# Indirect transfers of a routed feed-forward kernel, issued tile by tile at set units of TensorE's program

### What does this kernel compute?

```python
# layer 0: xf is x as 8192 x 256, tf the sequence's cond row for each token
shared = silu(xf @ w1) * (xf @ w3) @ w2                     # 256 -> 512 -> 256
s = sigmoid(concat([xf, tf]) @ router_W)                    # 8 experts
topk_idx = top_k(s + router_bias, 2)
gates = s_sel / (sum(s_sel) + 1e-9)
y_e = gelu(xf @ W1e[e]) @ W2e[e]                            # 256 -> 256 -> 256 per expert
x = x + (shared + sum over chosen e of gate_e * y_e) / 3
# layer 1: h starts as cond; z_t is x[:, t]
gate = sigmoid(h @ Wh.T + z_t @ Wz.T + b)
h = tanh(h * (1 - alpha) + gate * z_t)                      # 256 steps in order
x = x + all h
```

### Which lines change?

GpSimd walks through the units as the other engines do. A table gives for each tile of the scatter and of the gather the unit in which its two transfers are issued; before the first transfer of a unit GpSimd waits until TensorE has done the up matmuls of the unit before (s_up). Within a unit the sections are taken in rising order, in each the scatter and then the gather. The section's waits and its fence stay, ahead of its first tile. The scatter of section 1 gets units 7, 7, 8, 9, 9, 10, 11, 11, 12, 13, 13, 14; the gather of section 0 gets units 14, 14, 15, 15, 16, 17, 18, 19; the gather of section 5 gets 146, 146, 147, 147, 148, 149, 150, 151. The tables PE_AT, ACT_AT and DVE_AT, about 310 lines, are written anew: the same steps in the same order, most of them moved by some gaps.

```diff
+SCATTER_AT, GATHER_AT = [], []
+for _n in range(NS):
+    _first = (START[_n - 1] if _n else 0) + LOGITS_LAG + 6
+    _end = START[_n] - 5
+    SCATTER_AT.append([-1 if _n == 0 else _first + min(_j, _j * max(_end - _first, 1) // SECTIONS[_n]) for _j in range(SECTIONS[_n])])
+    _first = START[_n] + PAIRS[_n]
+    GATHER_AT.append([_first + max(_j, _j // 2 + 2) for _j in range(SECTIONS[_n])])
+CLEAR_AT = max(SCATTER_AT[1])
...
 PE_AT = {
...
-    (151, 5): ((FILL, 28), (STEP, 222),), (151, 7): ((STEP, 223), (FILL, 29),), (151, 8): ((STEP, 224),),
...
+    (151, 5): ((FILL, 28), (STEP, 222),), (152, 3): ((STEP, 223), (FILL, 29), (STEP, 224),),
...
-            def gather(n):
-
-                for i in range(NYS):
-                    pool.wait_ge(s_yw[i], 16 * len(range(i, PAIR0[n + 1], NYS)))
-                pass_fence()
-                for j in range(SECTIONS[n]):
-                    tile = TILE0[n] + j
...
+            def gather(n, j):
+
+                if j == 0:
+                    for i in range(NYS):
+                        pool.wait_ge(s_yw[i], 16 * len(range(i, PAIR0[n + 1], NYS)))
+                    pass_fence()
+                tile = TILE0[n] + j
...
+            def body(u):
+                paced = False
+                for n in range(NS):
+                    for at, transfer in ((SCATTER_AT, scatter), (GATHER_AT, gather)):
+                        for j in range(SECTIONS[n]):
+                            if at[n][j] == u.i:
+                                if not paced and u.i > 0:
+                                    pool.wait_ge(s_up, min(u.i, N_UNITS))
+                                    paced = True
+                                transfer(n, j)
+                if u.i == CLEAR_AT:
+                    clear_slots(2, 0, PAIRS[0], NPAIR)
+                    clear_slots(3, 1, PAIRS[1], NPAIR)
...
-            scatter(0)
+            for j in range(SECTIONS[0]):
+                scatter(0, j)
             clear_slots(1, 1, 0, PAIRS[1])
-            scatter(1)
-            clear_slots(2, 0, PAIRS[0], NPAIR)
-            clear_slots(3, 1, PAIRS[1], NPAIR)
-            gather(0)
-            for n in range(1, NS):
-                if n + 1 < NS:
-                    scatter(n + 1)
-                gather(n)
+            for u in UNITS:
+                body(u)
```

More of the change, by code:

```diff
@@ L22 @@
 EXPERT, SHARED, DRAIN = "expert", "shared", "drain"
-SECTIONS = (8, 12, 12, 12, 12, 8)
+SECTIONS = (8,12,12,12,12,8)
 GROUP = 4
@@ L84 @@
[L84 to L93, removed]
@@ new lines @@
+    (26, 3): ((STEP, 12),), (27, 2): ((STEP, 13),), (28, 0): ((STEP, 14),), (28, 6): ((STEP, 15),),
+    (29, 5): ((FILL, 3),), (29, 6): ((STEP, 16),), (30, 2): ((STEP, 17),), (30, 4): ((STEP, 18),),
+    (31, 7): ((STEP, 19),), (32, 2): ((STEP, 20),), (32, 4): ((STEP, 21),), (33, 2): ((STEP, 22),),
+    (33, 4): ((STEP, 23),), (34, 2): ((STEP, 24),), (34, 4): ((STEP, 25),), (35, 7): ((STEP, 26),),
+    (36, 5): ((STEP, 27),), (36, 9): ((STEP, 28),), (37, 2): ((STEP, 29),), (37, 12): ((STEP, 30),),
@@ new lines @@
+    (38, 1): ((STEP, 31),), (42, 8): ((FILL, 4), (STEP, 32), (FILL, 5),), (43, 0): ((STEP, 33),),
+    (43, 3): ((STEP, 34),), (43, 6): ((STEP, 35),), (44, 2): ((STEP, 36),), (44, 6): ((STEP, 37),),
+    (45, 6): ((STEP, 38),), (46, 0): ((STEP, 39),), (46, 4): ((STEP, 40),), (46, 7): ((FILL, 6), (STEP, 41),),
+    (47, 5): ((STEP, 42),), (48, 0): ((STEP, 43),), (48, 4): ((STEP, 44),), (49, 4): ((STEP, 45),),
+    (49, 5): ((STEP, 46),), (49, 6): ((STEP, 47),), (50, 4): ((FILL, 7),), (50, 6): ((STEP, 48),),
@@ new lines @@
+    (52, 2): ((STEP, 49),), (52, 4): ((STEP, 50),), (53, 2): ((STEP, 51),), (53, 4): ((STEP, 52),),
+    (54, 2): ((STEP, 53),), (55, 1): ((STEP, 54),), (55, 3): ((STEP, 55),), (55, 4): ((FILL, 8),),
+    (56, 1): ((STEP, 56),), (56, 4): ((STEP, 57),), (57, 3): ((STEP, 58),), (58, 1): ((STEP, 59),),
+    (58, 7): ((STEP, 60),), (59, 2): ((STEP, 61),), (59, 5): ((STEP, 62),), (60, 3): ((STEP, 63),),
+    (61, 0): ((FILL, 9),), (61, 6): ((STEP, 64),), (62, 2): ((STEP, 65),), (62, 4): ((STEP, 66),),
@@ new lines @@
+    (63, 2): ((STEP, 67),), (64, 1): ((STEP, 68),), (64, 5): ((STEP, 69),), (64, 9): ((STEP, 70),),
+    (65, 10): ((STEP, 71),), (66, 3): ((STEP, 72),), (67, 0): ((STEP, 73),), (67, 3): ((STEP, 74),),
+    (68, 0): ((STEP, 75),), (68, 3): ((STEP, 76),), (68, 6): ((STEP, 77),), (69, 2): ((STEP, 78),),
+    (69, 6): ((STEP, 79),), (70, 5): ((FILL, 10), (STEP, 80), (FILL, 11),), (71, 0): ((STEP, 81),),
+    (71, 4): ((STEP, 82),), (72, 1): ((STEP, 83),), (72, 8): ((STEP, 84),), (73, 6): ((STEP, 85),),
@@ new lines @@
+    (73, 8): ((STEP, 86),), (74, 3): ((STEP, 87),), (74, 7): ((STEP, 88),), (75, 1): ((FILL, 12),),
+    (75, 2): ((STEP, 89),), (75, 6): ((STEP, 90),), (76, 0): ((STEP, 91),), (76, 5): ((STEP, 92),),
+    (77, 1): ((STEP, 93),), (77, 5): ((STEP, 94),), (77, 6): ((STEP, 95),), (78, 2): ((FILL, 13), (STEP, 96),),
+    (78, 7): ((STEP, 97),), (79, 2): ((STEP, 98),), (81, 0): ((STEP, 99),), (81, 4): ((STEP, 100),),
+    (82, 1): ((STEP, 101),), (82, 6): ((STEP, 102),), (83, 3): ((STEP, 103),), (83, 5): ((FILL, 14),),
@@ new lines @@
+    (105, 5): ((STEP, 142),), (106, 6): ((STEP, 143),), (108, 0): ((FILL, 19),), (108, 2): ((STEP, 144),),
+    (108, 5): ((STEP, 145),), (109, 4): ((STEP, 146),), (110, 3): ((STEP, 147),), (111, 1): ((STEP, 148),),
+    (111, 4): ((STEP, 149),), (112, 2): ((STEP, 150),), (112, 6): ((STEP, 151),),
+    (113, 1): ((FILL, 20), (STEP, 152),), (113, 6): ((STEP, 153),), (114, 2): ((STEP, 154),),
+    (114, 4): ((STEP, 155),), (115, 3): ((STEP, 156),), (117, 0): ((STEP, 157),), (117, 5): ((STEP, 158),),
@@ new lines @@
+    (118, 2): ((STEP, 159),), (118, 4): ((FILL, 21), (STEP, 160),), (119, 2): ((STEP, 161),),
+    (120, 1): ((STEP, 162),), (120, 5): ((STEP, 163),), (121, 0): ((STEP, 164),), (121, 2): ((STEP, 165),),
+    (121, 9): ((STEP, 166),), (122, 1): ((STEP, 167),), (122, 4): ((STEP, 168),), (123, 0): ((STEP, 169),),
+    (124, 0): ((STEP, 170),), (124, 6): ((STEP, 171),), (125, 3): ((STEP, 172),), (125, 6): ((STEP, 173),),
+    (125, 7): ((STEP, 174),), (126, 3): ((STEP, 175),), (126, 4): ((FILL, 22), (STEP, 176),),
@@ new lines @@
+    (135, 4): ((STEP, 194),), (136, 1): ((STEP, 195),), (136, 4): ((STEP, 196),), (137, 5): ((STEP, 197),),
+    (139, 0): ((STEP, 198),), (140, 1): ((STEP, 199),), (140, 2): ((FILL, 26), (STEP, 200),),
+    (141, 0): ((STEP, 201),), (141, 2): ((STEP, 202),), (141, 6): ((STEP, 203),), (142, 3): ((STEP, 204),),
+    (143, 2): ((STEP, 205),), (144, 1): ((STEP, 206),), (144, 5): ((STEP, 207),),
+    (144, 6): ((FILL, 27), (STEP, 208),), (144, 10): ((STEP, 209),), (145, 2): ((STEP, 210),),
+    (145, 7): ((STEP, 211),), (146, 1): ((STEP, 212),), (146, 4): ((STEP, 213),), (147, 1): ((STEP, 214),),
@@ new lines @@
+    (20, 0): ((STATE, 3),), (20, 2): ((GATE, 4), (STATE, 4),), (21, 1): ((GATE, 5),),
+    (21, 6): ((STATE, 5), (GATE, 6),), (21, 7): ((STATE, 6),), (22, 2): ((Z, 2), (Z, 3), (GATE, 7),),
+    (22, 4): ((STATE, 7),), (22, 11): ((GATE, 8),), (23, 3): ((STATE, 8),), (23, 8): ((GATE, 9), (STATE, 9),),
+    (24, 5): ((GATE, 10),), (24, 6): ((STATE, 10),), (24, 8): ((GATE, 11),), (25, 4): ((STATE, 11),),
+    (25, 7): ((GATE, 12),), (26, 4): ((STATE, 12), (GATE, 13),), (26, 7): ((STATE, 13),), (26, 9): ((GATE, 14),),
@@ new lines @@
+    (35, 1): ((GATE, 26),), (35, 4): ((STATE, 26),), (35, 7): ((GATE, 27),), (36, 5): ((STATE, 27),),
+    (36, 7): ((GATE, 28), (STATE, 28),), (37, 0): ((GATE, 29),), (37, 1): ((STATE, 29),),
+    (37, 7): ((GATE, 30), (STATE, 30),), (38, 0): ((GATE, 31),), (38, 1): ((STATE, 31),), (42, 3): ((Z, 4),),
+    (42, 5): ((Z, 5),), (42, 7): ((GATE, 32), (STATE, 32), (GATE, 33), (STATE, 33),), (43, 1): ((GATE, 34),),
+    (43, 2): ((STATE, 34),), (43, 3): ((GATE, 35),), (43, 5): ((STATE, 35),), (43, 9): ((GATE, 36),),
@@ new lines @@
+    (44, 4): ((STATE, 36),), (44, 8): ((GATE, 37),), (45, 2): ((STATE, 37),), (45, 7): ((GATE, 38),),
+    (45, 9): ((STATE, 38),), (46, 1): ((GATE, 39),), (46, 2): ((STATE, 39), (Z, 6),), (46, 3): ((Z, 7), (GATE, 40),),
+    (46, 7): ((STATE, 40),), (47, 1): ((GATE, 41), (STATE, 41),), (47, 2): ((GATE, 42),),
+    (47, 6): ((STATE, 42), (GATE, 43), (STATE, 43),), (48, 0): ((GATE, 44),), (48, 9): ((STATE, 44),),
+    (49, 1): ((GATE, 45),), (49, 2): ((STATE, 45),), (49, 3): ((GATE, 46),), (49, 5): ((STATE, 46),),
@@ new lines @@
+    (70, 8): ((STATE, 80), (GATE, 81),), (70, 11): ((STATE, 81),), (71, 6): ((GATE, 82), (STATE, 82),),
+    (72, 0): ((GATE, 83),), (72, 2): ((STATE, 83),), (72, 5): ((GATE, 84),), (73, 5): ((STATE, 84),),
+    (73, 6): ((GATE, 85), (STATE, 85),), (73, 9): ((GATE, 86), (STATE, 86),),
+    (74, 2): ((GATE, 87), (STATE, 87), (Z, 12), (Z, 13),), (74, 4): ((GATE, 88),), (74, 11): ((STATE, 88),),
+    (75, 1): ((GATE, 89),), (75, 2): ((STATE, 89),), (75, 3): ((GATE, 90),), (75, 7): ((STATE, 90),),
@@ new lines @@
```

(140 more changed lines are left out.)

451 lines of the change are left out of this document (158 added, 293 removed).

### What does the profiler show before the change?

One profiled execution on the slowest core, in us unless ns is written; L12 is line 12 of the kernel. 1 busy time (PEld: TensorE's weight loads), 2 busy tenths in 40 slices (PEclk: granted clock), 3 DMA queues, 4 the chain that ended last, 5 costly groups with the idle time before them and its releaser, 6 DMA issues.

```text
span 955.7 us, 25107 instructions
## 1 busy us (share of the span) xinstructions
PE 756.1 (79%) x8750; PEld 547.7 (57%) x8750; DVE 560.5 (59%) x2034; ACT 450.6 (47%) x1321; POOL 266.4 (28%) x285
## 2 busy tenths in 40 slices
PE   0002598579999697999978999998999999999643
PEld 0002474258875366885537786656885558866432
DVE  3510355357557575747765846785756776468543
ACT  3200443236564354565533665454665446555333
POOL 1160047500635400363600073710242700024000
PEclk9999699798999797999988999998999999999655
DMA  9658675953944833664654594555774534533001
GB/s 282 185 198 232 127 174 182 222 98 68 225 153 115 172 90 89 170 202 126 140 119 101 129 215 142 140 99 84 167 184 117 139 68 84 119 111 101 12 13 33
DMA packets 203481, 129.63 MB, mean 136 GB/s; under 512 B 138562, under 2 KB 192356, under 8 KB 203364
## 3 DMA queue, kind: packets, MB, share of 16 engines
q1 hardware_dynamic: 188260, 86.03, 40.1%
q0 software_dynamic: 14384, 41.96, 14.7%
q10 hardware_dynamic: 720, 0.05, 0.1%
HBM read 39.90 MB, written 56.62 MB: 101 GB/s over the span
## 4 chain that ended last, share of the span: by engine, by line
PE 55%; DVE 13%; SPq 11%; issue 8%; ACT 6%; POOL 4%; DMA 3%; DVEq 0%; ACTq 0%; POOLq 0%
PE bank L1505 53%; SPq L791 6%; POOL x_slots_odd L934 2%; SPq L773 2%; POOL x_slots_even L934 2%; DVE taken L1340 2%; SPq L810 2%; DMA x_res<-in_x_dram 1%; DVE pre L1343 1%; PE bank L1661 1%; DVE hid_low L1302 1%; DVE r_part L1316 1%; ACT th L1054 1%; ACT hs_high L1062 1%; DVE full L1286 1%
## 5 line engine op out<-in xcount | busy, mean ns | idle before, releaser
L1505 PE MATMUL bank<-xe,w1e_high 128*128 128x128 f16 x1408 | 225.4, 223 | 48.7 <-DMA xe<-x_slots_even 43.7
L1505 PE MATMUL bank<-xs,w_high 128*128 128x512 f16 x512 | 172.8, 386 | 15.7 <-DVE full L1286 13.2
L1505 PEld LDWEIGHTS bank<-xe,w1e_high 128*128 x1408 | 119.5, 99 | 69.6 <-issue 55.0
L1505 PE MATMUL bank<-xe,w1e_low 128*128 128x128 f16 x704 | 154.6, 223 | 0.0
L919 POOL TENSOR_TENSOR fence_pool<-zero 128x1 f32<-128x1 f32 x12 | 2.9, 241 | 524.0 <-issue 262.6
L1054 ACT ACTIVATE th<-bank 128x64 f32<-128x64 f32 x256 | 57.1, 223 | 168.1 <-PE bank L1505 163.5
L1062 ACT ACTIVATE hs_high<-pre 128x64 f16<-128x64 f32 x256 | 65.5, 256 | 135.2 <-DVE pre L1343 127.0
L1302 DVE TENSOR_TENSOR hid_low<-full,hid_high 128x512 f16<-128x512 f32 x152 | 104.6, 688 | 40.5 <-ACT hid_high L1011 27.0
L1340 DVE SCALAR_TENSOR_TENSOR taken<-th,zq 128x64 f32<-128x64 f32 x256 | 57.5, 224 | 118.4 <-ACT th L1054 115.9
L1505 PE MATMUL bank<-hs_high,gwt_high 128*128 128x32 f16 x1024 | 79.9, 180 | 51.5 <-ACT hs_high L1062 51.5
L1505 PEld LDWEIGHTS bank<-hs_high,gwt_high 128*128 128x128 f16 x1024 | 70.8, 99 | 84.1 <-ACT hs_high L1062 67.0
(11 more groups left out here) (150 smaller groups left out, 1728.4 us busy)
## 6 DMA issues: line engine op xcount, KB each, us to landing
y_slots_even<-y_pair SPq DMA_DIRECT2D x44, 256.0 KB
y_slots_odd<-y_pair SPq DMA_DIRECT2D x44, 256.0 KB
x_tok<-in_x_dram SPq DMA_DIRECT2D x64, 128.0 KB, 2.9
x_res<-in_x_dram SPq DMA_DIRECT2D x64, 128.0 KB
out_dram<-o_tok SPq DMA_DIRECT2D x128, 64.0 KB
x_slots_odd<-zeros POOLq DMA_DIRECT2D x1, 4096.0 KB, 14.6
x_slots_even<-zeros POOLq DMA_DIRECT2D x1, 3072.0 KB, 14.5
zq<-in_L_cond_W1e_dram SPq DMA_DIRECT2D x4, 512.0 KB, 10.8
```

Of the source, the lines that this page charges most:

```text
L1505: return pe.matmul(out_ap, w, mov, start=start, stop=stop, skip_group_check=True)
```

### What were the times without the change?

| | |
|---|---|
| time, median of 3 | 957.07 us (956.42 to 958.79) |
| the profiled execution's own time | 957.46 us |
| its span | 955.7 us |
| mean granted TensorE clock | 0.923 |
| PE / DVE / ACT / POOL busy | 79% / 59% / 47% / 28% |
| PE busy, 112 to 206 us | 76.53 of 94.00 us |
| PE busy, 206 to 356 us | 132.65 of 150.00 us |
| PE busy, 356 to 500 us | 127.83 of 144.00 us |
| PE busy, 500 to 655 us | 146.62 of 155.00 us |
| PE busy, 655 to 800 us | 138.97 of 145.00 us |
| PE busy, 800 to 880 us | 78.98 of 80.00 us |
| PE busy, 880 to 956 us | 38.65 of 76.00 us |

### What was expected?

The prediction took the kernel to be bound by TensorE's program, other engines counting where they make it wait. It summed 957.1 + 5.2 + 0.5 - 1.8 = 961 us, with a range of 951 to 968 us.

### Faster or slower?

The edit hardly moved the run time (+0.46%).

The kernel after took 962.39 us (median of 10 runs, 959.53 to 964.50) against 957.95 us of the kernel before on the same chip (median of 11, 956.34 to 960.46): a ratio of 1.0046, 95% interval 1.0032 to 1.0059. The forecast was 961 us. The profiled execution took 960.79 us, its span is 959.0 us.

What follows compares the result with a forecast made beforehand.

Steps and rivals of the forecast that it cites:

- Unit 14: Section 0: four gather issues of about 1.0 + 0.3 us go ahead of scatter tile 11, putting 5.2 us onto the chain.
- Where it showed: TensorE's longest wait for VectorE, behind the residual load: 9.8 us becomes about 15 us, and later units shift with it.
- Unit 38: In the middle sections TensorE waits for the recurrence, not scattered or gathered data; spreading transfers gives little by itself. Unit not named.
- Tables: Steps placed anew on the engines: together with the lighter bursts they may give back 1 to 3 us, summed as 1.8.
- lighter bursts: GpSimd's transfers spread over units: together with the steps placed anew may give back 1 to 3 us.
- The end: Last tile gathered after unit 150 (ends about 873.3) instead of at 871.7 to 873.9: at most 1.5 us added, partly hidden.
- The other side: Sections 1 to 3: residual load and new step places save TensorE 8 to 10 us, near 952 us; faster by over 0.3%: 0.27.

### Why was the prediction right, and where it was right by luck?

**What decided.** The kernel after is 4.4 us slower (962.39 against 957.95 us, ratio 1.0046) because GpSimd issues all indirect transfers from one program in order, and in unit 14 the new rule puts four gathers of section 0 ahead of the last two transfers of section 1's scatter, on whose landing TensorE's next work hangs. Shown: with unit 14 alone put back to the old order (last scatter, then the 1 MB transfer of zeros that clears slots for section 2, then the gathers) the kernel took 956.58 against 956.26 us, ratio 1.0001 (0.9988 to 1.0015), and the loss is gone.

The new step tables hide a second loss of the same kind. With the new issue and the old step tables the kernel took 965.33 us (1.0090 of before). With the last scatter of section 1 put ahead of the two tiles of gathers in unit 14, and the last scatter of section 2 moved from between two tiles of gathers in unit 38 to unit 37, it took 956.65 us (1.0001). Nothing else was touched. With the new step tables, these two moves and the zeros in their old place, the kernel took 952.76 us, 0.9967 of before.

The Trainium skill, page "DMA: Bandwidth & Descriptors", section "SWDGE vs HWDGE vs iDMA", says that for the transfers that GpSimd issues only one queue is allocated. The traces here show the issue side: the starts of its indirect transfers are never closer than 1.25 us, whichever way they go. Whether the engine or the queue sets that, they do not show.

**Unit 14: right in cause and in size.** The forecast was that four gather issues ahead of the last scatter put 5.2 us onto the chain scatter, cast, transposes, residual load, TensorE. The last scatter started at 165.71 instead of 160.55 us, 5.2 us later, and TensorE resumed 5.8 us later. Undoing the order in full brought the kernel after from 1.0046 to 1.0001 of before. With only the scatter moved it stayed at 1.0018 (1.0001 to 1.0036): that leaves the zeros among SyncE's transposes, whose issues then take 2 us more.

**Where it showed: wrong.** The forecast let TensorE's longest wait grow from 9.8 to about 15 us. That wait grew by 0.4 us only. The delay went into the wait before it, 3.15 to 9.22 us, because VectorE stood still for the cast tokens, 10.94 instead of 4.86 us. The chain was the same, but the first engine that was held up passed the delay on at once, and the later wait then started late as well.

**Unit 38: missed.** The forecast held that elsewhere the transfers are not on TensorE's path. For the kernel before that is so: from 206 to 800 us TensorE waits 39.8 us for the recurrence (hs_high, hs_low) and 0.5 us for sums with gathered data (r_sum). The new order made it untrue. With the old tables the scatter between the gathers of section 1 delayed these by two issues, 2.6 us; VectorE then waited 1.06 and 1.78 us for them, and TensorE fell another 4.8 us behind by unit 42, of which some 4 us stayed. Asking who stands ahead of whom, as was done for unit 14, would have pointed at this place too, but also at units 66 and 94, which have the same arrangement and cost nothing: without the two bad places VectorE waited at most 0.15 us for any gathered tile. What it costs with the new tables is open: moving that tile changed nothing with the zeros among the transposes (1.0018 both times) and 0.34% with the zeros in their old place (1.0001 and 0.9967).

**Tables: sized 1 to 3 us together with the lighter bursts.** The tables alone gave 1.6 us (954.14 against 955.76, ratio 0.9984, at the edge of the noise) at the old issue order. At the new order they gave more, 0.44% (from 1.0090 to 1.0046); in the kernel after VectorE waits 0.15 us for a gathered tile at unit 38's place, which agrees with that. Lighter bursts gave nothing: paced issue with the old tables, without the bad places, is at 1.0001. So that 5.2 + 0.5 - 1.8 us came close to the measured 4.4 is in part luck: a missed loss (about 4 us at unit 38 with the old tables) and a larger gain by the tables cancelled.

**The end: small, as forecast.** The last gather is issued later (876.79 against 872.95 us), but TensorE's waits from 870 us on are the recurrence's, 29.3 against 29.0 us. Putting the last 36 steps back changed the time by nothing that shows (1.0048 against 1.0046). What the forecast did not have: the new places of these steps cost 1.2 to 1.9 us behind unit 151 in every trace that has them.

**The other side** (952 us by better tables and lighter bursts) was not the kernel's way, but it was near: 952.76 us were reached with the new tables and the transfers of units 14 and 38 in the better order. It was not reached by lighter bursts.

**Open.** Two programs that are the same up to unit 36, both with the zeros right behind the last scatter, had the residual landed at 178.8 and at 182.3 us. Why the load itself takes 5.9 us in one and 8.2 us in the other was not settled, and neither was why the one that also has unit 38's scatter moved is 0.34% faster. In the kernel after the zeros stand as close behind the last scatter as before, and the chain from that scatter to the residual load's last issue is as long (12.6 us), so that no part of its own loss is seen to come from them; the traces have a cost only where the scatter was moved without them.

### What carries over to other kernels?

When transfers of one engine are laid out anew over a program, write down for each slot what stands ahead of what, and let those go first whose landing releases the next work, not those of the lower index: four issues of 1.3 us at one wrong place put 5 us onto TensorE's chain, and two at another some 4 us, while spreading the more than two hundred others cost nothing. Such a list shows where to look, not what it costs: the same arrangement stood in two later units without any loss. When a transfer is moved back, move what stood behind it too, or it lands among other work. Test the issue order and the tables that were fitted to it apart from each other; here one hid the loss of the other. If a stage's last transfer falls beside the burst that the next stage needs, issue it one slot earlier.

### What was not expected of the hardware?

- The load of the residual took 5.9 to 8.2 us from its last issue to its landing at the same place of the program (5.88 in the kernel before, 6.98 with unit 14's scatter first, 8.18 with the zeros in their old place as well, 5.86 with unit 38's scatter moved too), one execution each. The chain rows of the third:

```profile
161.47 2.43 DMA x_slots_odd<-x_parts,where
...
174.11 8.18 DMA x_res<-in_x_dram
```

- The last scatter transfer of section 1 landed 2.41 to 2.44 us after its start in all ten traces, whatever stood ahead of it, so it was the number of issues ahead of it and not its own duration that counted.
- A 1 MB transfer of zeros from GpSimd's queue that ran among SyncE's transposes made one issue of SyncE take 2.11 instead of 1.27 us and the next 1.70 instead of 0.59 us.
